# Scores and first probabilities in query halves in a cross-attention on eight cores

### What does this kernel compute?

```
scores = einsum('bqd,bkd->bqk', Q, K) * scale      # Q: norm of x; K = V = ctx (2, 8192, 512)
scores = where((qpos >= len) & (kpos >= len), NEG, scores)
attn   = softmax(scores, axis=2)
x      = x + einsum('bqk,bkd->bqd', attn, V) @ W.T + b
```

### What was edited?

The last score chunk is computed for queries 0 to 255, then for 256 to 511. Copies, maxima, transposes, reductions and the spread are done for each half; TensorE's queue has the second half's score tiles between them. The first probability chunk goes in six pieces (per half: tile 0, tile 1, tiles 2 and 3), and TensorE's first value products follow in that order, some before the second half's transposes. The second probability chunk also goes by halves. The low part of the first value chunk is made in two pieces, and its place and that of other VectorE work are moved. The residual and the two rows are issued behind value chunk 5 instead of 3, and the residual's additions are one chunk later. No product is added or left out.

```
-                if n == N_VAL + 3:
+                if n == N_VAL + 5:
                     sp.wait_ge(p_lo, 1)
                     sp.wait_ge(sum_kept, 1 + CT)
                     sp.dma_start(resid, ...)
...
-        PIECES = [(0, slice(0, NQ // 2)), (0, slice(NQ // 2, NQ))] + [(k, slice(0, NQ)) for k in range(1, CT)]
+        HALF = [slice(0, NQ // 2), slice(NQ // 2, NQ)]
+        PIECES = [(keys, cols) for cols in HALF for keys in (slice(0, 1), slice(1, 2), slice(2, CT))]
...
+            # VectorE, in program order
+            keep_half(0, 0)
+            maximum_half(0, 0)
+            context_low(slice(0, 2))
...
+            keep_half(3, 0)
+            context_low(slice(2, CT))
+            keep_half(0, 1)
+            reduce_half(0)
+            maximum_half(0, 1)
+            keep_half(1, 1)
+            piece_shift(0)
+            maximum_half(1, 1)
+            piece_shift(1)
+            keep_half(2, 1)
+            piece_low(0)
+            maximum_half(2, 1)
+            keep_half(3, 1)
+            piece_low(1)
+            piece_shift(2)
+            reduce_half(1)
+            piece_low(2)
+            piece_shift(3)
+            piece_shift(4)
+            piece_low(3)
+            piece_shift(5)
+            half_shift(0)
+            piece_low(4)
+            piece_low(5)
+            lo_part(N_VAL + 1)
+            half_low(0)
+            half_shift(1)
...
+            # TensorE, in program order
+            for k in range(CT):
+                pe.wait_ge(scores_kept, LAST_CHUNK + k - 7)
+                score_tile(LAST_CHUNK + k, HALF[0]).then_inc(half_products, 1)
+            pe.wait_ge(half_kept, 1)
+            score_tile(LAST_CHUNK, HALF[1]).then_inc(products, 1)
...
+            turn_statistics(0)
+            score_tile(LAST_CHUNK + 1, HALF[1]).then_inc(products, 1)
+            spread_half(0)
+            for k in range(2, CT):
+                score_tile(LAST_CHUNK + k, HALF[1]).then_inc(products, 1)
...
+            first_values(0, range(0, 1))
...
+            turn_statistics(1)
+            pe.wait_ge(tile_lo, 2)
+            first_values(0, range(1, 2))
+            pe.wait_ge(tile_shifted, 3)
+            spread_half(1)
...
+            first_values(0, range(2, CT))
...
+            first_values(1, range(2, CT))
```

More of the change, by code:

```diff
@@ L278, in program @@
         max_kept = sem("max_kept")
+        half_products = sem("half_products")
+        half_kept = sem("half_kept")
+        half_maxed = sem("half_maxed")
+        context_lo = sem("context_lo")
+        half_shifted = sem("half_shifted")
+        half_exp = sem("half_exp")
+        half_hi = sem("half_hi")
+        half_lo = sem("half_lo")
         sum_kept = sem("sum_kept")
@@ L380, in first_tile @@
             return chunk[:, :, k * P:(k + 1) * P]
-        PIECES = [(0, slice(0, NQ // 2)), (0, slice(NQ // 2, NQ))] + [(k, slice(0, NQ)) for k in range(1, CT)]
+        HALF = [slice(0, NQ // 2), slice(NQ // 2, NQ)]
+        LAST_CHUNK = CT * (KC - 1)
+        PIECES = [(keys, cols) for cols in HALF for keys in (slice(0, 1), slice(1, 2), slice(2, CT))]
         LAST_PIECE = len(PIECES) - 1
@@ L450, in _ @@
                     sp.dma_start(qneg[:, :], xattn_b.partition_broadcast(P)).then_inc(xattn_b_loaded, 16)
-                    sp.wait_ge(stat_mm, 1)
+                    sp.wait_ge(stat_mm, 3)
                     sp.dma_start(run_max[:, :], slot_gamma.partition_broadcast(P)).then_inc(slot_gamma_loaded, 16)
@@ L583, in _ @@
             act.wait_ge(setup_done, 1)
-            for n in range(1, N_VAL + 2):
+            for n in range(1, N_VAL + 1):
                 hi_part(n)
             nc.scalar.activation(table[:, 0:1], exp_up[:, 0:1], ACT.Exp)
-            for i, (k, cols) in enumerate(PIECES):
+            for i, (keys, cols) in enumerate(PIECES):
                 act.wait_ge(*((tile_shifted, i + 1) if i < LAST_PIECE else (shifted, 1)))
-                nc.scalar.activation(S[:, k, cols], S[:, k, cols], ACT.Exp, bias=exp_up[:, 0:1],
+                nc.scalar.activation(S[:, keys, cols], S[:, keys, cols], ACT.Exp, bias=exp_up[:, 0:1],
                                      scale=DOWN / D ** 0.5).then_inc(tile_exp if i < LAST_PIECE else exp_done, 1)
                 act.wait_ge(*((tile_exp, i + 1) if i < LAST_PIECE else (exp_done, 1)))
-                nc.scalar.activation(pp[0][0][:, k, cols], S[:, k, cols], ACT.Copy).then_inc(
+                nc.scalar.activation(pp[0][0][:, keys, cols], S[:, keys, cols], ACT.Copy).then_inc(
                     tile_hi if i < LAST_PIECE else p_hi, 1)
+                if i == 1:
+                    hi_part(N_VAL + 1)
+            for h, cols in enumerate(HALF):
+                rows = S[:, CT:2 * CT, cols]
+                act.wait_ge(*((half_shifted, 1) if h == 0 else (shifted, 2)))
+                nc.scalar.activation(rows, rows, ACT.Exp, bias=exp_up[:, 0:1],
+                                     scale=DOWN / D ** 0.5).then_inc(half_exp if h == 0 else exp_done, 1)
+                act.wait_ge(*((half_exp, 1) if h == 0 else (exp_done, 2)))
+                nc.scalar.activation(pp[1][0][:, :, cols], rows, ACT.Copy).then_inc(half_hi if h == 0 else p_hi, 1)
             n_squares = [0]
@@ L622, in _ @@
             SCALED = {13: range(0, 5), 14: range(5, 10), 15: range(10, ST)}
-            exponentials(1)
             for j in range(1, KC):
-                act.wait_ge(exp_done, j + 1)
                 if j >= 2:
+                    act.wait_ge(exp_done, j + 1)
                     act.wait_ge(products, products_after(N_VAL + j - 2))
-                nc.scalar.activation(pp[j % 2][0], S[:, CT * j:CT * (j + 1), :], ACT.Copy).then_inc(p_hi, 1)
+                    nc.scalar.activation(pp[j % 2][0], S[:, CT * j:CT * (j + 1), :], ACT.Copy).then_inc(p_hi, 1)
                 if j in SCALED:
@@ L982, in keep_maximum @@
                 nc.vector.tensor_tensor(run_max[:, :], run_max[:, :], S[:, tile, :], ALU.max).then_inc(max_kept, 1)
-            for j in range(KC):
+            for j in range(KC - 1):
                 keep_scores(CT * j)
@@ L989, in _ @@
                     keep_scores(CT * j + k)
[L990 to L999, removed]
@@ L1000, in _, with keep_half @@
-            nc.vector.memset(one16, 1.0).then_inc(ones_ready, 1)
-            dve.wait_ge(stat_mm, 3)
-            def piece_shift(i):
-                k, cols = PIECES[i]
-                nc.vector.tensor_tensor(S[:, k, cols], S[:, k, cols], psum[:, 2, cols], ALU.subtract).then_inc(
-                    tile_shifted if i < LAST_PIECE else shifted, 1)
+                keep_maximum(CT * j + CT - 1)
+            def keep_half(k, h):
+                tile, cols = LAST_CHUNK + k, HALF[h]
+                dve.wait_ge(*((half_products, k + 1) if h == 0 else (products, tile + 1)))
+                nc.vector.scalar_tensor_tensor(
+                    S[:, tile, cols], qneg[:, cols], kmask[:, tile:tile + 1], psum[:, tile % 8, cols],
+                    ALU.mult, ALU.add).then_inc(half_kept if h == 0 else scores_kept, 1)
@@ new lines, in maximum_half @@
+            def maximum_half(k, h):
+                tile, cols = LAST_CHUNK + k, HALF[h]
+                if h == 0:
+                    dve.wait_ge(half_kept, k + 1)
+                    dve.wait_ge(*((half_maxed, k) if k else (max_kept, LAST_CHUNK + 1)))
+                else:
+                    dve.wait_ge(scores_kept, tile + 1)
+                    dve.wait_ge(max_kept, tile + 1)
+                nc.vector.tensor_tensor(run_max[:, cols], run_max[:, cols], S[:, tile, cols], ALU.max).then_inc(
+                    half_maxed if h == 0 else max_kept, 1)
@@ new lines, in context_low, with reduce_half @@
+            def context_low(ks):
+                dve.wait_ge(split_hi, N_VAL + 1)
+                nc.vector.scalar_tensor_tensor(flat(w[0][1][:, ks, :]), raw[0][:, ks.start * 512:ks.stop * 512], UP,
+                                               flat(w[0][0][:, ks, :]), ALU.mult, ALU.subtract).then_inc(
+                    split_lo if ks.stop == CT else context_lo, 1)
+            def reduce_half(h):
+                dve.wait_ge(stat_mm, 2 * h + 1)
+                for u in range(2):
+                    last = nc.vector.tensor_reduce(col[:, u, 2 * h:2 * h + 2],
+                                                   psum[:, u, HALF[h]].rearrange("p (a n) -> p a n", a=2), AX.X, ALU.max)
+                link(last)
+                nc.vector.tensor_tensor(rcol[:, 2 * h:2 * h + 2], col[:, 0, 2 * h:2 * h + 2], col[:, 1, 2 * h:2 * h + 2],
+                                        ALU.max).then_inc(stat_dve, 1)
@@ L1008, in piece_low @@
+            def piece_shift(i):
+                keys, cols = PIECES[i]
+                dve.wait_ge(stat_mm, 2 if i < 3 else 4)
+                nc.vector.tensor_tensor(
+                    S[:, keys, cols], S[:, keys, cols],
+                    psum[:, 2, cols].unsqueeze(1).broadcast_to([P, keys.stop - keys.start, NQ // 2]),
```

(95 more changed lines are left out.)

### What did one profiled run look like?

How to read it: one execution, slowest core, us unless ns; L and a number is a source line. 1 busy time by engine, 2 the same in 40 slices (tenths; PEclk the granted TensorE clock), 3 DMA queues, 4 the chain that set the end, 5 groups by cost and what they waited for, 6 DMA issues and landing times.

```text
span 825.9 us, 12933 instructions; the slowest of 8 cores (820.9 to 826.1 us)
## 1 busy us (share of the span) xinstructions
PE 791.9 (96%) x5362; PEld 496.1 (60%) x5362; DVE 601.0 (73%) x673; ACT 464.5 (56%) x644; POOL 186.9 (23%) x94
## 2 busy tenths in 40 slices
PE   7999999989989999999978799999999999999997
PEld 6544444444434444457466655545688888888885
DVE  5977777778588887677589988988767655765662
ACT  4111111136464788835479744658387866776772
POOL 0000000004987766730057600003330000000000
PEclk9999999999999999999999999999999999999999
DMA  6633333331666222222830000001264476447610
GB/s 177 169 102 102 102 102 102 102 103 52 178 204 203 102 103 102 103 86 103 201 103 2 2 2 1 1 1 52 98 201 161 154 256 204 144 163 256 191 66 13
DMA packets 18058, 94.32 MB, mean 114 GB/s; under 512 B 2384, under 2 KB 2896, under 8 KB 8272
## 3 DMA queue, kind: packets, MB, share of 16 engines
q1 hardware_dynamic: 18000, 93.50, 36.4%
HBM read 89.04 MB, written 0.26 MB: 108 GB/s over the span
## 4 chain that ended last, share of the span: by engine, by line
PE 72%; DVE 9%; ACT 8%; issue 4%; DMA 3%; SPq 2%; POOL 1%; DVEq 0%; ACTq 0%
PE psum L1425 22%; PE psum L1427 22%; PE psum L1426 22%; SPq L477 2%; DMA raw<-in_ctx_stream 2%; ACT A L688 2%; ACT S L613 2%; ACT A L629 2%; DVE S L1023 1%; PE psum L1624 1%; PE psum L1450 1%; DVE A L1120 1%; DVE A L1028 1%; PE psum L1825 1%; POOL run_sum L515 1%
## 5 line engine op out<-in xcount | busy, mean ns | idle before, releaser
L550 ACT ACTIVATE whi<-raw 128x2048 f16<-128x2048 f32 x52 | 99.2, 1907 | 198.3 <-PE psum L1427 150.0
L515 POOL TENSOR_TENSOR run_sum<-run_sum,S 128x512 f32<-128x512 f32 x64 | 117.6, 1837 | 230.8 <-DVE A L1028 196.6
L899 DVE SCALAR_TENSOR_TENSOR wlo<-raw,whi 128x2048 f16<-128x2048 f32 x51 | 121.2, 2376 | 57.5 <-ACT whi L550 57.4
L1425 PE MATMUL psum<-whi,A 128*128 128x512 f16 x288 | 109.8, 381 | 7.2 <-DVE A L1028 4.4
L1427 PE MATMUL psum<-whi,A 128*128 128x512 f16 x288 | 109.9, 382 | 0.0
L1426 PE MATMUL psum<-wlo,A 128*128 128x512 f16 x288 | 109.8, 381 | 0.0
L1425 PE MATMUL psum<-A,whi 128*128 128x512 f16 (+1 forms) x272 | 99.7, 367 | 0.3 <-DVE A L928 0.3
L1426 PE MATMUL psum<-A,whi 128*128 128x512 f16 (+1 forms) x272 | 99.7, 366 | 0.0
L1427 PE MATMUL psum<-A,wlo 128*128 128x512 f16 (+1 forms) x272 | 99.7, 366 | 0.0
L1425 PE MATMUL psum<-S,whi 128*128 128x256 f16 (+1 forms) x304 | 84.6, 278 | 1.0 <-DVE S L928 1.0
L1425 PE MATMUL psum<-S,A 128*128 128x256 f16 (+1 forms) x416 | 83.5, 236 | 1.4 <-POOL A L528 1.0
(11 more groups left out here) (194 smaller groups left out, 1524.5 us busy)
## 6 DMA issues: line engine op xcount, KB each, us to landing
raw<-in_ctx_stream SPq DMA_DIRECT2D x31, 1024.0 KB, 6.3
raw<-in_first_stream SPq DMA_DIRECT2D x16, 1024.0 KB, 11.6
A<-in_first_stream SPq DMA_DIRECT2D x16, 1024.0 KB, 15.2
S<-in_second_stream SPq DMA_DIRECT2D x8, 1024.0 KB, 6.7
raw<-in_square_stream SPq DMA_DIRECT2D x5, 1024.0 KB, 5.7
S<-in_slot_embeds SPq DMA_DIRECT2D x4, 1024.0 KB, 9.6
S<-A SPq DMA_DIRECT2D x32, 128.0 KB, 2.4
A<-in_x SPq DMA_DIRECT2D x4, 256.0 KB, 6.3
```

The source lines that it names most:

```text
L515: nc.gpsimd.tensor_tensor(run_sum[:, :], run_sum[:, :], S[:, tile, :], ALU.add).then_inc(sum_kept, 1)
L550: nc.scalar.activation(flat(w[u][0]), raw[u], ACT.Copy, scale=1.0 if n == N_WQ else UP).then_inc(split_hi, 1)
L899: nc.vector.scalar_tensor_tensor(flat(w[u][1]), raw[u], UP, flat(w[u][0]), ALU.mult, ALU.subtract).then_inc(split_lo, 1)
L1425: nc.tensor.matmul(out_, lhs[0], rhs[0], start=start, stop=False)
```

### What were the times without the change?

| | before |
|---|---|
| three timed runs, us | 866.67 (median), 825.35 to 935.5 |
| the profiled execution's own time, us | 827.92 |
| spans of its eight cores, us | 820.9 to 826.1 |
| core shown | span 826.1 us |
| busy share PE, DVE, ACT, POOL | 96%, 73%, 56%, 23% |
| masked copy of a score tile, 128x512 (L975) | 746 ns |
| low part of a context chunk (L899) | 2376 ns |
| shift of a 128x256 piece (L1005), one of three | 1.35 us for three |
| high part of a chunk (L550) | 1907 ns |

### What was expected?

The prediction took TensorE to bound the kernel, with chunks of 10.4 us following each other. Its terms, 3 + 4 = 7 us off 827, gave 820 us, range 811 to 862.

### What happened to the run time?

Faster: a run takes 0.65% less time than it did.

Over 7 runs each, the changed kernel took 821.89 us (median, lowest 820.61) against 853.11 us (lowest 825.35) for the kernel before. The ratio of the two is 0.9935, with a 95% interval of 0.9908 to 0.9963: 5.4 us of 827. In some executions of any kernel here one die runs at a lower clock; they lift the medians of before, also the 866.67 us at the head of this document, and are left out of every ratio.

A forecast was written before the change was run, and what follows sets the result against it.

The forecast's parts named there:

- two terms: Gains for TensorE at two stops: 3 us at the turn from scores to values, 4 us at value chunk 3's next context load.
- The load of value chunk 4: Context load issued at 206.45 behind the residual; with the residual two chunks later it can start near 201, returning 4 us.
- The turn from scores to values: Last score product to first value product: second-half score products fill TensorE's 3.4 us idle; chunk 2 gains 3 us.
- The stop before chunk 2: At value chunk 2: its low part comes near 205 us, where TensorE could use it at 204.
- The low clock after the old turn: After the turn's idle time TensorE's granted clock is 0.50; the slow stretch costs about 1.7 us more.
- 9.3 that fit: After the old turn: 6 matmuls ran in 2 us where the prediction said 9.3 fit.
- Nothing behind passes the gain up: Behind the two stops, nothing uses up the 7 us gain, for TensorE is the limit there too.
- The strongest way to be slower: VectorE's many small operations stop TensorE, lowering its clock; the residual delays a later context chunk, 4 us each: about 833 us.

### Why the prediction came out as it did

The changed kernel took 0.9935 of the time of the kernel before (interval 0.9908 to 0.9963), 5.4 us less. The prediction, 7 us less than 827 and so 820 us, had the direction and the two places; it oversized the whole by 1.6 us, missed a wait that the change brings, and named no dependence between its two terms.

**The main cause.** Two changes that gain together. The last score chunk and the first probabilities in query halves let TensorE reach value chunk 2 about 4 us sooner. The load of value chunk 4 no longer stands in the DMA queue behind a wait on GpSimd and 1.5 MB of other loads, so that this lead is not spent waiting. With the residual moved alone the kernel took 0.9966 of the time before, with the halves alone 1.0035, with both 0.9935. Beside halves the move of the residual is worth 1.0035 less 0.9935, 8.3 us; without them 2.8 us.

**The turn from scores to values, forecast at 3 us: right in kind, 1 us too small.** On core 4 chunk 2 starts at 203.9 instead of 208.1 us. Of 5.9 us TensorE was busy 5.39 instead of 2.46, and chunk 1 started at 192.4 where 194 was forecast. The stop before chunk 2, forecast at 1 us, measured 0.92 us. The low clock after the old turn was real (0.50), but it was hardly a loss of its own: with filler matmuls in the idle time the clock stayed at 1.00 and chunk 1 still started at 197.1 us on core 4 instead of 197.7, because VectorE's low part ended only then. (That kernel took 0.9967 of the time before, 2.7 us less; its chunks 2 to 5 start as before, and where the gain comes from is not shown.) The term holds because the halves bring that low part forward as well. The Trainium skill, "TensorE: Matmul & The Clock Gate", Part 1, gives an idle array 1.2 GHz and a busy one 2.4; the rows agree on the two levels, 6 matmuls in 2 us against 11. The forecast set the 6 beside "9.3 that fit", which is 2 us over 0.216; a window also counts the matmuls across its edges, so that 11 is the number at the full clock.

**The load of value chunk 4, forecast at 4 us: right for the slowest core.** Core 4 gained another 4.2 us between chunk 2 and chunk 5, the wait of 2.4 us and the half clock behind it. It was one core's number: chunk 4 started between 228.4 and 232.7 us over the eight cores, on two of them with no wait, and it is the late ones that set the time. The reason given was mostly the wait on GpSimd. That wait alone is not enough: with it kept and only the transfers moved, the ratio was 0.9937, as for the changed kernel. With the residual right behind chunk 4's load, moving at nearly the old time (206.28 instead of 204.99 us), chunk 4 was on time too. So the 1.5 MB ahead of the load are needed for the delay; whether they would do it without the wait was not run. The Trainium skill, "DMA: Bandwidth & Descriptors", section on queues, rings and completion order, says that each DMA engine consumes the descriptors of one ring in order. The trace agrees: behind the residual the load took from 206.45 to 222.33 us, 15.9 us, and with nothing ahead of it, in the changed kernel, 5.9 us (200.5 to 206.4).

The way from this load to TensorE is longer than the prediction says. In the kernel before, on core 4, the load's own two parts were ready at 226.6 us, ahead of the 228.8 at which TensorE was free. What came late was the low part of chunk 4's probabilities, which doesn't use the load at all: ScalarE has its exp and its copy behind the high part of the load in program order.

```profile
216.32 2.28 DVE L1023 TENSOR_TENSOR S<-S,psum 128x2048 f32<-128x2048 f32 x1
...
224.15 1.99 ACT L613 ACTIVATE S<-S,exp_up 128x2048 f32<-128x2048 f32 x1
224.28 2.29 DVE L899 SCALAR_TENSOR_TENSOR wlo<-raw,whi 128x2048 f16<-128x2048 f32 x1 [5.68 <-ACT whi L550]
226.17 1.91 ACT L629 ACTIVATE A<-S 128x2048 f16<-128x2048 f32 x1
```

Chunk 4's shift was done at 218.6 us, and its exp began at 224.15. Another cure would be that exp ahead of the high part; it was not run.

**The two terms added as if independent: a step that was not made.** With the halves alone TensorE came 3.3 us sooner on core 4 to a load that was there when it always was (222.19 us), and its wait grew from 2.4 to 4.7 us. On core 7, the slowest, the load also came later (226.44 instead of 222.63 us) and the wait was 9.7 us. The clock fell behind the wait on all eight cores instead of one, and the kernel is 2.9 us slower than before. The forecast's 3 us for the turn exist only after the 4 us are taken.

**"Nothing behind passes the gain up": this step failed.** The residual's additions went one step later, so that the last (1.75 us) fell into the same step of VectorE as the causal cast (1.17 us). Shift, exp, copy and low part of chunk 11 all came later, and TensorE waited 1.76 us. Core 4's lead of 8.4 us at chunk 5 is 6.6 us at chunk 11. With the cast three steps later the wait is 0.49 us, chunk 11 starts 1.2 us sooner, and the ratio is 0.9907. The 5.4 us and this 1.2 make 6.6, near the forecast's 7. The times gained less than core 4 because another core is now the slowest: core 7, whose span fell only from 822.7 to 820.1 us, where core 4's fell from 826.1 to 818.0. Core 7 is late long before the changed part: its first score product starts at 13.4 us and its last score chunk at 170.3, those of the other cores at 11.2 to 12.3 and 168.0 to 169.1. Why it starts late wasn't tried.

**The strongest way to be slower did not come.** More small operations on VectorE made no low clock in the turn (1.00 in every window of core 4), and the residual beside the slot loads delayed no chunk.

**The number beside the measured times.** The sum was taken from the profiled execution of 827.92 us and not from the median 866.67. That was right, since 820 is near the 820.61 and 821.89 measured. Against that median it reads as a gain of 5%, which the sum never claimed; the upper end of 862 stood for that spread and was not needed.

### What carries over to other kernels?

When TensorE is to arrive sooner at a stage, look at the loads of the next few chunks: a load that sits behind a wait and other transfers in the same queue doesn't come sooner with it, and an earlier arrival there becomes idle time and then, here, a low clock. Ask as well which other work stands behind that load in an engine's program order. Judge two parts of a change by running each alone; here one alone was slower than nothing. When work that the path doesn't need is moved by a step, count what else the engine has in the step where it lands.

### What did the runs show of the hardware?

- Idle stretches of TensorE of 2.4 to 9.7 us were followed by a spell at 1.2 GHz on some or all cores: chunk 4 took 11.8 to 13.2 us instead of 10.4 with the halves alone. After waits of 2.3 and 3.6 us in the kernel before (cores 2 and 6) it took 10.3 and 10.4, and after one of 2.4 us on core 4 it took 12.0; so equal waits cost unequal amounts.
- GpSimd's four additions of 512 columns, which open the wait of the DMA queue, took 9.19 us in the changed kernel (core 4, from 197.01) and 7.3 us in the kernel before (197.65 to 204.91), and the residual behind that wait went out at 207.29 us instead of 204.99 with the halves alone. So the halves, by themselves, also opened this wait later. Each of these additions took either about 1.27 or about 3.2 us: one of the four was long before, two were after. The cause wasn't tried.
- A low clock that is taken away need not give time back: 24 filler matmuls held it at 1.00, and the next wait, 1.66 us, took nearly all of it (chunk 1 at 197.1 instead of 197.7 us).
